# Relative attention in a Trainium2 kernel: one of four score maxima moved from VectorE to ScalarE

## The diff under test

The subtraction for head 2 goes from VectorE to ScalarE, as an activation that forms `-t + max`. VectorE keeps head 3 and forms `-(t - max)`, so that both heads of the pair have the same sign; the exponential of that pair then has scale -1. TensorE waits for both engines' semaphores before it turns the pair. ScalarE's new instruction stands at the end of its loop body, behind the copies of the biases, and acts two units ahead.

```diff
+        shifted_a = st.sem("shifted_a")
@@ turned, TensorE
                     if pair == 0:
                         pe.wait_ge(shifted_p, n + 1)
                     else:
-                        pe.wait_ge(shifted_v, 2 * n + 2)
+                        pe.wait_ge(shifted_a, n + 1)
+                        pe.wait_ge(shifted_v, n + 1)
@@ probabilities, ScalarE
-                    a_.activation(pT[:, n % PTB, 2 * pair:2 * pair + 2], psR[ring["T", n, pair] % RING][:], ACT.Exp
+                    a_.activation(pT[:, n % PTB, 2 * pair:2 * pair + 2], psR[ring["T", n, pair] % RING][:], ACT.Exp,
+                                  scale=-1.0 if pair else 1.0
                                   ).then_inc(exp_done, 1)
+
+                def shift(n):
+                    a_.wait_ge(max_done, 4 * n + 3)
+                    a_.activation(t[:, n % 4, 2], t[:, n % 4, 2], ACT.Identity, bias=mx[:, n % 4, 2:3], scale=-1.0
+                                  ).then_inc(shifted_a, 1)
@@ the loop over units, ScalarE
                     if live(n + AHEAD):
                         take_biases(n + AHEAD, 0)
                         take_biases(n + AHEAD, 1)
+                    if live(n + SHIFT):
+                        shift(n + SHIFT)
@@ shift, VectorE
-                    for g in (2, 3):
-                        v.wait_ge(max_done, 4 * n + g + 1)
-                        v.tensor_scalar(t[:, n % 4, g], t[:, n % 4, g], mx[:, n % 4, g:g + 1], None, ALU.subtract
-                                        ).then_inc(shifted_v, 1)
+                    v.wait_ge(max_done, 4 * n + 4)
+                    v.tensor_scalar(t[:, n % 4, 3], t[:, n % 4, 3], mx[:, n % 4, 3:4], -1.0, ALU.subtract, ALU.mult
+                                    ).then_inc(shifted_v, 1)
```

## What the kernel has to compute

```python
content = jnp.einsum('bhik,bhjk->bhij', q, k) / scale
offsets = jnp.clip(idx[None, :] - idx[:, None], -w, w) + w        # w = 128
rp = jnp.einsum('bhik,rk->bhir', q, Wr) + br
pos = jnp.take_along_axis(rp, jnp.broadcast_to(offsets, (b, h, s, s)), axis=-1)
attn = jax.nn.softmax(content + pos, axis=-1)
out = jnp.einsum('bhij,bhjk->bhik', attn, v)
```

## The kernel as it stood

| what | value |
|---|---|
| time before, median of three | 4902.43 us (4898.69 to 4926.91) |
| profiled execution: its time | 4921.25 us |
| profiled execution: its span | 4919.6 us |
| first and last start of the instruction that the change halves (L3598) | 420.5 and 1143.5 us |
| busy over the whole span: PE, DVE, ACT, POOL | 68%, 55%, 35%, 39% |

### One profiled run, no edit

How to read it: one execution, slowest core, us unless ns; L and a number is a source line. 1 busy time by engine, 2 the same in 40 slices (tenths; PEclk the granted TensorE clock), 3 DMA queues, 4 the chain that set the end, 5 groups by cost and what they waited for, 6 DMA issues and landing times. The chain is left out here.

```text
span 4919.6 us, 77235 instructions
## 1 busy us (share of the span) xinstructions
PE 3340.6 (68%) x26231; PEld 2158.0 (44%) x26270; DVE 2694.7 (55%) x6795; ACT 1713.1 (35%) x3357; POOL 1934.8 (39%) x2130
## 2 busy tenths in 40 slices
PE   7916888987948853898985866264446644888655
PEld 4913666665745641343432654262246431222334
DVE  4525999996424654545442657253336524777661
ACT  1703555552532111544441213041024112666411
POOL 4855555452763434333321435450144341111114
PEclk9957999997978975999996987576557656999765
DMA  4536888884441041223213023330043332111134
GB/s 146 87 69 204 264 246 255 263 254 156 104 56 42 14 136 54 64 53 72 54 43 91 7 55 101 120 55 27 30 120 80 92 81 83 56 61 57 58 85 93
DMA packets 478913, 490.19 MB, mean 100 GB/s; under 512 B 48294, under 2 KB 436333, under 8 KB 476205
## 3 DMA queue, kind: packets, MB, share of 16 engines
q1 hardware_dynamic: 399980, 407.81, 27.6%
q0 software_dynamic: 75104, 71.31, 8.2%
q10 hardware_dynamic: 3456, 6.29, 0.3%
HBM read 304.13 MB, written 211.44 MB: 105 GB/s over the span
## 5 line engine op out<-in xcount | busy, mean ns | idle before, releaser
L3280 POOL TENSOR_TENSOR a_t<-a_t,a_mx 128x1024 f32<-128x1024 f32 x128 | 242.3, 1893 | 352.2 <-DVE a_mx L3563 352.0
L1704 DVE TENSOR_REDUCE a_mx<-a_psR 128x2 f32<-128x1024 f32 x256 | 300.9, 1219 | 100.5 <-PE a_psR L1543 89.3
L3463 ACT ACTIVATE a_pT<-a_psR 128x1024 f32<-128x1024 f32 x256 | 256.5, 1023 | 238.5 <-PE a_psR L3387 236.8
L1635 ACT ACTIVATE a_pT<-a_psR 128x1024 f32<-128x1024 f32 x256 | 260.9, 1024 | 220.2 <-PE a_psR L1561 216.6
L3563 DVE CUSTOM_DVE_ANT_0 a_t<-a_psR,a_pos 128x512 f32<-128x512 f32 x512 | 321.9, 682 | 25.9 <-PE a_psR L3361 17.5
L3387 PE MATMUL a_psR<-a_ident,a_t 128*128 128x128 f32 x2048 | 282.2, 288 | 55.1 <-DVE a_mx L3563 54.2
L3387 PEld LDWEIGHTS a_psR<-a_ident,a_t 128*128 128x128 f32 x2048 | 232.4, 146 | 111.3 <-DVE a_mx L3563 72.4
L4338 POOL DMA_INDIRECT X<-m_ys,m_xi x156 | 245.0, 1570 | 54.3 <-issue 44.7
L1230 DVE TENSOR_REDUCE a_mx<-a_psR 128x1 f32<-128x512 f32 (+1 forms) x256 | 147.4, 618 | 174.0 <-PE a_psR L1012 173.5
L938 POOL TENSOR_SCALAR_AFFINE_SELECT a_pT<-a_pT 128x256 f32<-128x256 f32 (+1 forms) x192 | 104.1, 542 | 340.6 <-ACT a_pT L1117 339.1
L1117 ACT ACTIVATE a_pT<-a_psR 128x384 f32<-128x384 f32 (+1 forms) x384 | 181.1, 523 | 117.2 <-PE a_psR L1032 101.7
(11 more groups left out here) (550 smaller groups left out, 8917.6 us busy)
## 6 DMA issues: line engine op xcount, KB each, us to landing
PR<-a_rp SPq DMA_DIRECT2D x128, 512.0 KB, 5.1
a_pos<-PR SPq DMA_DIRECT2D x64, 768.0 KB, 6.6
a_pos<-PR SPq DMA_DIRECT2D x64, 512.0 KB, 5.6
a_spreadi<-INV SPq DMA_DIRECT2D x32, 512.0 KB, 8.3
XS<-in_XS_fill_dram SPq DMA_DIRECT2D x6, 2574.0 KB, 12.8
m_xs<-XS SPq DMA_DIRECT2D x24, 528.0 KB, 5.5
r_wgu<-in_L_wgu_dram SPq DMA_DIRECT2D x64, 192.0 KB, 2.4
XR<-in_XR_fill_dram SPq DMA_DIRECT2D x2, 5070.0 KB, 19.1
```

The lines of the kernel that those rows point to most:

```text
L1635: a_.activation(pT[:, n % PTB, 2 * pair:2 * pair + 2], psR[x % RING][:], ACT.Exp).then_inc(exp_done, 1)
L1704: v.tensor_reduce(mx[:, u // 4 % 2, u % 4, 2 * pair:2 * pair + 2], psR[x % RING][:], AX.X, ALU.max, negate=True).then_inc(max_done, 1)
L3280: pool.tensor_tensor(t[:, n % 4, 0:2], t[:, n % 4, 0:2], bc(mx[:, n % 4, 0:2], T), ALU.subtract).then_inc(shifted_p, 1)
L3463: a_.activation(pT[:, n % PTB, 2 * pair:2 * pair + 2], psR[ring["T", n, pair] % RING][:], ACT.Exp).then_inc(exp_done, 1)
```

## Measured

Change in run time: -0.38%.

| | before | with the change |
|---|---|---|
| time, median of 17 executions each | 4906.58 us (4895.52 to 4926.91) | 4888.88 us (4875.52 to 4906.83) |
| ratio | | 0.9962, 95% interval 0.9949 to 0.9974 |
| first to last subtraction on VectorE, profiled execution | 723.0 us | 692.0 us |
| span of the profiled execution | 4919.6 us | 4883.3 us |

The kernel became faster by 0.38%, which is 18.6 us by the ratio (the two medians lie 17.7 us apart); the interval is 13 to 25 us. So the pair of traces shows where time went, and the ratio says how much.

A forecast was written before the change was run, and what follows sets the result against it. VectorE was taken as the limit, then TensorE. At most 52 us of TensorE's waits would go; less some turned into bias waits, 38 us (0.30 us a unit) gave 4865 us, 8 in 10 between 4835 and 4900 us.

The forecast's parts named there:

- VectorE the fullest engine, TensorE close behind: Before the change VectorE is busy 5.23 us of a 5.71 us unit, TensorE 5.09; afterwards TensorE becomes the limit.
- ScalarE's instruction harmless in its place: ScalarE's added 128x512 activation takes 0.6 us, raising it from 3.28 to about 3.9 us a unit, far from full.
- The relief itself: Taking one of two subtractions of 863 ns mean off VectorE leaves it about 4.4 us a unit.
- TensorE's waits for VectorE go, 52 us at most, 38 us in fact: TensorE's waits for maxima before turning scores, 0.40 us x 128 units, end; some gain becomes bias waits, leaving 38 us.
- The trip of the biases as the rival: Shorter units leave too little time for the biases' DRAM trip, eating all gain: about 13 us slower, 4915 us; chance unstated.

## Review

### Why the direction was right and the size was not

**The main cause.** Moving one subtraction a unit from VectorE to ScalarE (all four maxima are still taken on VectorE) made the kernel 18.6 us faster (0.9962, interval 0.9949 to 0.9974), where 38 us had been forecast. It took 64 us of work off VectorE in the stage, and in the profiled pair 33 of them came back as VectorE's idle time: it waits 15.4 us longer for scores that TensorE has yet to make and 11.4 us longer for biases that come back from DRAM. TensorE's waits for the maxima, whose end was to be the gain, fell from 54.2 to 42.7 us only. That the measured 4889 us lies within the stated 4835 to 4900 us is owed to the width of that range: the direction came from the mechanism, the closeness did not.

**VectorE the fullest engine, TensorE close behind: right.** VectorE was busy for 663.1 of 723.0 us in the stage. With the round trip of the biases left out it was busy for 662.4 of 684.4 us. With the change TensorE was the fuller one, as forecast: 619.6 against 599.1 of 692.0 us.

**ScalarE's instruction harmless in its place: right.** It took 735 ns instead of the 600 ns forecast, but with this instruction left out, and VectorE's relief kept, the kernel took 0.9965 of the time before, the same as with it.

**The relief itself: mis-sized.** The forecast took 863 ns a unit off VectorE, half of the pair. Over the whole execution 256 subtractions took 210.2 us before and 128 took 129.3 us after: 81 us, 632 ns a unit. The whole of VectorE's busy time, in which instructions that overlap count once, fell by 64 us in the stage, 0.50 us a unit; 4.4 us a unit had been forecast to remain, and 4.74 us did. It is the cheaper place in the pair that went: before, the first subtraction of a pair took 1120 ns on average and the second 600 ns, and the remaining one now stands first. In the timeline of the kernel before, a pair of subtractions and GpSimd's own:

```profile
792.47 1.89 POOL L3280 TENSOR_TENSOR a_t<-a_t,a_mx 128x1024 f32<-128x1024 f32 x1 [3.02 <-DVE a_mx L3563]
...
793.54 1.50 DVE L3598 TENSOR_SCALAR a_t<-a_t,a_mx 128x512 f32<-128x512 f32 x2
```

The two subtractions of this pair took 1108 and 473 ns: the first overlaps GpSimd's instruction, which ended at 794.36 us, the second came after it. The remaining one always overlaps it. The durations (minimum, median, maximum in ns) of VectorE's subtraction with the change:

```profile
L3607 DVE TENSOR_SCALAR a_t<-a_t,a_mx x128: 992/999/1069, 418.6 to 1110.6; 128x512 f32<-128x512 f32 x128
```

In the timeline it ended 0.27 to 0.30 us after GpSimd's subtraction in each of the 124 units between 430 and 1110 us. It is GpSimd's end that sets when it ends. The Trainium skill's page "SBUF — State Buffer", section "Who interferes with whom", says that VectorE in a two-port mode and GpSimd share one port pair, that whichever of the two issues first holds it for its whole instruction while the other waits, and that `tensor_scalar` can enter such a mode. The trace agrees, with 0.47 us for the subtraction alone and 1.0 us against GpSimd.

**"TensorE's waits for VectorE go, 52 us at most, 38 us in fact": this step failed.** All these waits had been booked as ones that a subtraction less on VectorE would end, since the profile's row names VectorE's maximum as what was waited for. The runs show three parts. With the subtractions as before and only the trip of the biases left out, the waits fell from 54.2 to 34.1 us, and with the trip given a unit more and a fifth buffer to 33.3 us: 20 us were the trip's. The change doesn't touch them, since with the subtraction moved the same two steps still took 24 and 20 us off these waits (42.7 to 18.7 and to 22.5 us). Of the rest the change removed 11 to 15 us. And 19 to 23 us stayed even with both the trip's waits gone and the subtraction moved. The trace shows what lay ahead of each wait, which is not yet proof of its cause. If the waits are sorted by the mending of biases that VectorE did in the 5 us before TensorE went on, 30 us before and 29 us with the change followed a mending that had waited for its transfer, 17 and 11 us a mending that ran against computing of GpSimd, and 7 and 3 us neither. Of the 19 to 23 us that stayed without the trip's waits, 16 us followed a mending against GpSimd in either case.

On TensorE's side the 31 us of the profiled pair are 11 us less idle time and 20 us less busy time, at a granted clock of 0.97 instead of 0.95. The forecast had no term for busy time, and how much of it the change brings stays open: between a second execution of the kernel before and the kernel with VectorE's relief alone, the waits for the maxima fell by 14.0 us and the busy time by 3.6 us.

A mending against GpSimd, and the wait of TensorE that follows it, in the changed kernel:

```profile
788.17 0.81 POOL L3256 CAST a_parts<-a_whole 128x512 bf16<-128x512 f32 x1
788.43 2.45 DVE L3564 SCALAR_TENSOR_TENSOR a_pos<-a_later,a_rp,a_pos 128x128 f32<-128x128 f32 x4
...
789.05 1.16 POOL L3257 TENSOR_TENSOR a_rest<-a_whole,a_parts 128x512 f32<-128x512 f32 x1
...
792.15 1.09 PE L3389 MATMUL a_psR<-a_ident,a_t 128*128 128x128 f32 x8 [0.69 <-DVE a_mx L3573]
```

Four mendings take 2.45 us while GpSimd splits the next sequence's queries and keys, and 1.13 us in the median of the 70 groups of this trace that met no computing of GpSimd. With one subtraction less ahead of it, VectorE comes to the mending sooner and meets GpSimd's work longer. Before, the slow groups mostly began 0.12 us after the second of GpSimd's two instructions had begun; with the change they mostly begin 0.26 us after the first and meet both. So 19 groups of 2.0 to 2.2 us before became 15 of 2.4 us and more, and the line's total rose from 129.5 to 134.1 us. No run moved GpSimd's splitting elsewhere, so what it costs the kernel is read from the trace and not tested. The same section of the Trainium skill's page "SBUF — State Buffer" says that a VectorE instruction with two inputs in SBUF contends with a GpSimd instruction that reads SBUF; here the trace agrees, with 1.13 and 2.45 us.

**The trip of the biases as the rival: right as a cost, unsettled as a loss.** The forecast had said that some of the gain would turn into waits for returning biases. They rose by 11.4 us inside the stage. But with those waits all but gone (a unit more of lead, a fifth buffer) the change was worth 21 us, against 18.6 us with them; with the trip left out altogether, 28 us. The intervals of the three overlap, so that the share of the gain which the trip took, nothing to some 10 us by the middle values, stays open. What the trip costs each kernel is shown: by the ratios some 28 us before, with the trip left out or given more time, and 30 to 37 us with the change.

**A check from the other side.** With the lead of seven units and the old four buffers, ScalarE's copies wait for VectorE (147.3 us) and TensorE for them in nearly every unit; there the change took 52.7 us off VectorE's busy time and was worth 51 us. VectorE was not full in that kernel (busy for 646.4 of 765.3 us); its work was a link of a chain that TensorE waited for in nearly every unit. So the relief passed through nearly in full there, and by less than a third, 18.6 of 64 us, where only some of TensorE's waits hang on it.

### What to carry to other kernels

A row "TensorE waits for VectorE's result" names the last link; before the whole wait is booked as the gain of shortening one VectorE instruction, follow what VectorE itself waited for just ahead of it. Where two engines are within some per cent of each other (5.23 and 5.09 us of a 5.71 us unit here), much of the work taken off the fuller one can come out as its idle time: of 64 us, 31 shortened the stage in the profiled pair, and the kernel became 18.6 us faster. And of two like instructions that run beside another engine's, what moving one saves may be the cheap one: compare minimum and maximum (472 and 1182 ns), not the mean of 863.

### What the runs showed of the hardware

VectorE's subtraction of 128x512 took 0.47 to 0.48 us in the 65 cases of the kernel before in which GpSimd did nothing, and 0.66 to 0.68 us in the 28 in which it only issued transfers. With the change it ended 0.27 to 0.30 us after GpSimd's subtraction, in each of 124 units. Its mending of four 128x128 blocks, a different operation with two inputs in SBUF, went from 1.13 to as much as 2.45 us against GpSimd's casts and subtractions. TensorE's clock went down after a stretch of waiting: in the kernel before, the stretch from 580 to 600 us, in which VectorE was idle for almost a quarter of the time, had a granted clock of 0.83, that is part of it at the lower of the two levels, and the next 20 us were at 1.00 again. Within it TensorE was busy for 3.12 of the first 5 us, and the next 10 us had clocks of 0.71 and 0.60:

```profile
580.00:600.00 20.00, 16.95 (x228) 12.21 (x220) 15.26 (x45) 9.21 (x14) 5.51 (x3) 0.83 0.90 290
580.00:585.00 5.00, 3.12 (x60) 2.13 (x48) 2.86 (x10) 2.20 (x4) 0.00 (x0) 1.00 0.99 281
585.00:590.00 5.00, 4.15 (x56) 2.76 (x56) 4.49 (x14) 1.61 (x3) 1.90 (x1) 0.71 0.96 296
590.00:595.00 5.00, 5.00 (x34) 3.94 (x36) 4.09 (x11) 2.08 (x4) 1.90 (x1) 0.60 1.03 378
600.00:620.00 20.00, 19.06 (x303) 13.53 (x298) 18.58 (x53) 13.21 (x19) 7.43 (x5) 1.00 0.86 263
```

Over whole stages the clock does not simply follow the waits: with VectorE's relief alone it was 0.95, with 38.5 us of waits for the maxima, and in a second execution of the kernel before 0.96, with 52.5 us.
